# Attention and routed-FFN kernel: order of the rotations, place of two sums, order of transfers, first high parts

**Profile.** How to read it: one execution, slowest core, us unless ns; L and a number is a source line. 1 busy time by engine, 2 the same in 40 slices (tenths; PEclk the granted TensorE clock), 3 DMA queues, 4 the chain that set the end, 5 groups by cost and what they waited for, 6 DMA issues and landing times.

```text
span 1140.1 us, 21210 instructions
## 1 busy us (share of the span) xinstructions
PE 1055.6 (93%) x6960; PEld 664.6 (58%) x6960; DVE 879.4 (77%) x2018; ACT 556.4 (49%) x819; POOL 754.0 (66%) x408
## 2 busy tenths in 40 slices
PE   3889996799999999999999999999999999999997
PEld 3889995445555555655465546555555555555454
DVE  7999987778776877787778777877777777868633
ACT  4645543545454545444444444455444544445544
POOL 3456635577765676767676767766777676768764
PEclk9989999799999999999999999999999999999999
DMA  5543236232134212421242123312422141212100
GB/s 197 184 149 103 102 97 209 80 100 67 26 93 95 75 39 56 130 74 37 56 129 74 38 56 111 88 42 56 111 72 59 47 121 58 72 38 57 38 2 19
DMA packets 62119, 92.85 MB, mean 81 GB/s; under 512 B 23266, under 2 KB 41060, under 8 KB 61548
## 3 DMA queue, kind: packets, MB, share of 16 engines
q1 hardware_dynamic: 62060, 92.16, 28.5%
HBM read 47.57 MB, written 16.78 MB: 56 GB/s over the span
## 4 chain that ended last, share of the span: by engine, by line
PE 46%; DVE 13%; issue 13%; POOL 7%; DMA 2%; ACT 2%; SPq 1%; POOLq 0%; DVEq 0%; ACTq 0%
PE a_bank_s L1360 12%; PE a_bank_o L1383 10%; PE a_bank_f L1286 6%; DVE a_scanned L1146 6%; PE a_bank_d L1396 4%; PE a_bank_m L1329 3%; PE a_bank_s L1370 3%; PE a_bank_f L110 3%; POOL a_psum L961 3%; DVE kept_work L1116 2%; PE a_bank_f L1274 2%; POOL a_q L936 2%; ACT kept_qs L1066 2%; POOL a_ol L946 2%; DVE a_bank_d L1165 1%
## 5 line engine op out<-in xcount | busy, mean ns | idle before, releaser
L1146 DVE CUSTOM_DVE_ANT_0 a_scanned<-a_bank_m,a_alibi 128x512 bf16<-128x512 f32 x502 | 325.7, 686 | 184.4 <-PE a_bank_m L1329 181.0
L1066 ACT ACTIVATE kept_qs<-a_bank_s 128x1024 f32<-128x1024 f32 x256 | 262.2, 1024 | 360.2 <-PE a_bank_s L1370 360.1
L957 POOL TENSOR_TENSOR a_psum<-kept_qs 128x1024 f32<-128x1024 f32 x64 | 153.1, 2392 | 254.0 <-PE a_bank_d L1396 136.6
L961 POOL TENSOR_TENSOR a_psum<-a_psum,kept_qs 128x1024 f32<-128x1024 f32 x126 | 303.6, 2410 | 15.4 <-ACT kept_qs L1066 7.9
L1383 PE MATMUL a_bank_o<-kept_qs,a_v 128*64 128x512 f32 x1024 | 251.4, 606 | 0.1
L1360 PE MATMUL a_bank_s<-a_q,a_k 64*128 64x512 f32 x1536 | 241.2, 418 | 2.0 <-ACT kept_qs L1066 0.9
L1360 PEld LDWEIGHTS a_bank_s<-a_q,a_k 64*128 64x128 f32 x1536 | 128.5, 185 | 123.2 <-issue 71.6
L1383 PEld LDWEIGHTS a_bank_o<-kept_qs,a_v 128*64 128x64 f32 x1024 | 62.7, 136 | 117.0 <-issue 108.2
L1329 PE MATMUL a_bank_m<-a_k,a_q 64*128 64x512 f32 x502 | 106.1, 417 | 19.7 <-DVE a_mx L1146 16.8
L1116 DVE TENSOR_TENSOR kept_work<-kept_work 128x512 f32<-128x512 f32 x62 | 103.8, 1675 | 3.5 <-DMA kept_work<-a_qsin 3.5
L1370 PE MATMUL a_bank_s<-a_qrow,a_krow 64*128 64x512 f32 x512 | 101.7, 392 | 2.0 <-DMA a_qrow<-a_nml 2.0
(11 more groups left out here) (199 smaller groups left out, 1723.5 us busy)
## 6 DMA issues: line engine op xcount, KB each, us to landing
a_alibi<-in_alibi SPq DMA_DIRECT2D x32, 512.0 KB, 3.7
kept_work<-a_qsin SPq DMA_DIRECT2D x124, 128.0 KB, 2.3
kept_xT<-scratch_xt SPq DMA_DIRECT2D x16, 512.0 KB, 5.4
kept_xT<-scratch_xt SPq DMA_DIRECT2D x32, 256.0 KB, 6.2
kept_qs<-in_x SPq DMA_DIRECT2D x8, 512.0 KB, 4.1
scratch_xt<-kept_outs SPq DMA_DIRECT2D x8, 512.0 KB, 4.6
scratch_xt<-xTl SPq DMA_DIRECT2D x8, 512.0 KB, 5.3
scratch_res<-kept_acc SPq DMA_DIRECT2D x8, 512.0 KB, 3.1
```

What stands on the lines that cost most here:

```text
L957: pool.tensor_tensor(psum[:], p[:, 0], p[:, 1], ALU.add).then_inc(psum_done, 1)
L961: pool.tensor_tensor(psum[:], psum[:], p[:, kt], ALU.add).then_inc(psum_done, 1)
L1066: act.activation(p[:, kt], bank_s[:], ACT.Exp).then_inc(exp_done, 1)
L1146: dve.tensor_tensor_reduce(out=scanned[:, j], in0=bank[:, j], in1=alibi[:, g % 2, i // TT, j], scale=1.0, scalar=LOWEST, op0=ALU.add, op1= ...
```

**Timings so far.**

| what | value |
|---|---|
| median of 3 runs | 1139.36 us (1138.7 to 1141.05) |
| profiled execution: own time | 1141.94 us |
| profiled execution: span of its records | 1140.1 us |
| TensorE busy | 1055.6 us, 93% |
| VectorE busy | 879.4 us, 77% |
| GpSimd busy | 754.0 us, 66% |
| ScalarE busy | 556.4 us, 49% |
| chain that ended last | TensorE 46%, VectorE 13%, issue 13%, GpSimd 7% |
| granted TensorE clock, mean | 0.986 |

**Reference program.**

```python
xn = layernorm(x)                                  # x: (8, 512, 256)
q = (xn @ Wq).reshape(b, l, 16, 64)                # 16 heads; k and v have 4, each used by 4 query heads
q = q * cos + rotate_half(q) * sin                 # the rotation
k = k * cos + rotate_half(k) * sin
attn = q @ k.T / 8 + slopes * rel                  # 512 x 512 per head, slopes * (key - query)
out = softmax(attn) @ v
x = x + out @ Wo + routed_ffn(xn)                  # the FFN half is phase one of the kernel
```

**Modification.** Each line below is one of these: in group 2 the two key rotations stand one behind each of the first two scans, where both stood before the first; the second half of group 2's query sum and of the key sum go from VectorE to GpSimd; the sums of group 3 and the query rotations stand a unit later in most groups; the sync queue issues the maxima's row and the query swap ahead of the loads of `xT` and of the slopes; and at the start of phase two VectorE copies the first high parts that DMAs brought, takes its first rotations behind two scans, and the copies of the first key and slope rows are all ScalarE's.

```diff
@@ start of phase two, sync queue @@
-        for n, done in enumerate((hi_in, lo_in)):
-            at = slice(2 * n, 2 * n + 2)
-            sp.dma_start(k[:, at].bitcast(F32), kept.ks[:, at].bitcast(F32)).then_inc(done[0], 16)
-            sp.dma_start(q[:, 0, at].bitcast(F32), kept.qs[:, 0, at].bitcast(F32)).then_inc(done[1], 16)
+        sp.dma_start(k[:, 1:4].bitcast(F32), kept.ks[:, 1:4].bitcast(F32)).then_inc(lo_in[0], 16)
+        sp.dma_start(q[:, 0, 2:4].bitcast(F32), kept.qs[:, 0, 2:4].bitcast(F32)).then_inc(lo_in[1], 16)
         load_alibi(1)
...
         place_max(0, 0)
-        load_alibi(2)
         swap_queries(2)
         for g in (2, 3):
             place_v(0, g)
+        load_alibi(2)
@@ body of the sync queue @@
+                if not (is_last(b) and g == KV - 1):
+                    place_max(s + 1, (g + 1) % KV)
+                if projects(b, g):
+                    swap_queries(s + 3)
                 if g == 0 and not is_last(b):
                     sp.wait_ge(q_mm, 2 * (s + 4))
                     load_xt(sp, dram, kept, b + 1)
                 if s + 3 < STEPS:
                     load_alibi(s + 3)
-                if not (is_last(b) and g == KV - 1):
-                    place_max(s + 1, (g + 1) % KV)
-                if projects(b, g):
-                    swap_queries(s + 3)
@@ gpsimd @@
+        def sum_queries(f, n):
+            pool.wait_ge(swap_in, SWAP_IN * (f + 1))
+            pool.wait_ge(q_mul, 4 * (f + 1))
+            pool.wait_ge(q_sum, 2 * f + n)
+            pool.tensor_tensor(straight[:, n], straight[:, n], swapped[:, n], ALU.subtract).then_inc(q_sum, 1)
+
+        def sum_keys(b, n):
+            pool.wait_ge(kswap_in, SWAP_IN * (b + 1))
+            pool.wait_ge(k_sum, 2 * b + n)
+            pool.tensor_tensor(kcos[:, n], kcos[:, n], kswapped[:, n], ALU.subtract).then_inc(k_sum, 1)
...
-                    if u == (3 if g == 2 else 2) and rotates(b, g):
+                    if u == 3 and g == 2 and rotates(b, g):
+                        sum_queries(s + 2, 1)
+                    if u == 2 and g == 3 and not is_last(b):
+                        sum_keys(b + 1, 1)
+                    if u == (3 if g >= 2 else 2) and rotates(b, g):
                         lo_queries(s + 2, (g + 2) % KV, 0)
@@ scalar @@
-                    if u == (2 if g == 2 else 1) and rotates(b, g):
+                    if u == (2 if g >= 2 else 1) and rotates(b, g):
                         queries_hi(s + 2, (g + 2) % KV, 0)
@@ vector, start @@
+        dve.tensor_copy(k[:, 0], kept.ks[:, 0].bitcast(F32)).then_inc(hi_set, 1)
+        for m in range(2):
+            dve.tensor_copy(q[:, 0, m], kept.qs[:, 0, m].bitcast(F32)).then_inc(hi_set, 1)
...
-        for n in range(2):
-            turn_queries(1, n)
-        dve.wait_ge(mem_set, 4)
+        dve.wait_ge(mem_set, 1)
         for i in range(UNITS):
-            if i == TT:
+            if i == 2:
+                for n in range(2):
+                    turn_queries(1, n)
+            if i == UNITS - 1:
                 for n in range(2):
                     sum_queries(1, n)
             maxima(0, 0, i, FIRST[i % 2])
@@ vector, body @@
-                    if u == 0 and g == 2 and not is_last(b):
-                        for n in range(2):
-                            turn_keys(b + 1, n)
                     if (m := max_unit(b, g, u)):
                         maxima(*m)
+                    if u in (0, 1) and g == 2 and not is_last(b):
+                        turn_keys(b + 1, u)
...
-                    n = u - (1 if g == 2 else 0)
-                    if n in (0, 1) and rotates(b, g):
+                    n = u - (0, 0, 2, 1)[g]
+                    if n in ((0,) if g == 2 else (0, 1)) and rotates(b, g):
                         sum_queries(s + 2, n)
...
-                    if (g, u) in ((2, 3), (3, 2)) and not is_last(b):
-                        sum_keys(b + 1, g - 2)
-                    n = u - (3 if g % 2 == 1 else 4)
+                    if u == 4 and g == 2 and not is_last(b):
+                        sum_keys(b + 1, 0)
+                    n = u - (5 if g == 2 else 4)
                     if n in (0, 1) and projects(b, g):
                         turn_queries(s + 3, n)
@@ tensor, start @@
-        queries(1)
-        values(0, bank_o)
+        queries(1, 0)
         for i in range(UNITS):
             maxima(0, 0, i, FIRST[i % 2], 1)
             if i == 1:
+                queries(1, 1)
+            if i == 2:
+                values(0, bank_o)
+            if i == 3:
                 values(1, bank_d)
```

More of the change, by code:

```diff
@@ L752, in phase_two @@
     rows_set, late_rows, mem_set = sem("rows_set"), sem("late_rows"), sem("mem_set")
-    alibi_in, hi_in, lo_in = [sem("alibi_in0"), sem("alibi_in1")], [sem("k_hi_in"), sem("q_hi_in")], [sem("k_lo_in"), sem("q_lo_in")]
+    alibi_in, hi_set, lo_in = [sem("alibi_in0"), sem("alibi_in1")], sem("hi_set"), [sem("k_lo_in"), sem("q_lo_in")]
     slopes, keyrows = kept.slopes, kept.swapped[:, 0]
@@ L926, in _ @@
     def _(pool):
+        pool.memset(mx[:], 0.0).then_inc(mem_set, 1)
         pool.memset(krow[:].bitcast(F32), 0.0).then_inc(mem_set, 1)
@@ L930, in _ @@
             if g == 0:
-                pool.memset(mx[:], 0.0).then_inc(mem_set, 1)
                 pool.memset(ones[:], 1.0).then_inc(mem_set, 1)
@@ L1041, in _ @@
         act.wait_ge(kept.slopes_in, 2 * 16)
-        act.wait_ge(mem_set, 2)
-        act.activation(*key_rows_of(1), ACT.Copy).then_inc(rows_set, 1)
-        act.activation(*slope_rows(1, 0), ACT.Copy).then_inc(rows_set, 1)
+        act.wait_ge(mem_set, 3)
+        for j in range(2):
+            act.activation(*key_rows_of(j), ACT.Copy).then_inc(rows_set, 1)
+            act.activation(*slope_rows(j, 0), ACT.Copy).then_inc(rows_set, 1)
         for half in range(2):
@@ L1123, in turn_keys @@
             else:
-                dve.wait_ge(hi_in[0], 16)
+                dve.wait_ge(hi_set, 3)
                 dve.wait_ge(lo_in[0], 16)
@@ L1316, in maxima @@
                 if isinstance(b, int) and b == 0:
-                    pe.wait_ge(hi_in[0], 16)
+                    if n == 0:
+                        pe.wait_ge(hi_set, 1)
+                    else:
+                        pe.wait_ge(lo_in[0], 16)
                 else:
@@ L1321, in maxima @@
                 if isinstance(f, int) and f == 0:
-                    pe.wait_ge(hi_in[1], 16)
+                    pe.wait_ge(hi_set, 2 + m)
                 else:
```

**Estimate beforehand.** TensorE was taken to bound phase two, with 45.7 us of its waits as ceiling; 8 + 1.5 + 2 us, less about 1.5, gave 10 us won: 1129.5 us, 1120 to 1139 in eight of ten cases.

**After the run.** New time over old: 1.0098, so slower.

| | before | after |
|---|---|---|
| median of 4 runs | 1140.20 us | 1151.74 us (1148.79 to 1154.64) |
| profiled execution: own time, span | 1141.94, 1140.1 us | 1154.64, 1152.9 us |
| ratio, 95% interval | | 1.0098 (1.0073 to 1.0123) |

A forecast was written before the change was run, and what follows sets the result against it.

The forecast's parts named there:

- The gain in the steady part: Phase two, mostly group 2: net about 1.2 us a batch, over seven batches 8 us.
- a projection that finds its bank still held: Group 2: second query rotation stands behind an accumulation waiting for TensorE; the projection into that bank may wait about 0.5 us.
- the other transposes: Transposes outside the targeted waits: they wait with VectorE already caught up, so they were left alone; no gain counted.
- the two sums on GpSimd: GpSimd, busy 66%, takes two more per batch, about 3.5 us; its weight sums end early enough before row-sum matmuls.
- The step that failed: Group 2: ending most of TensorE's 0.73 and 0.81 us waits for VectorE, less about 0.5 us for a projection.
- the GpSimd sums delay the roundings behind them in ScalarE's order, so that exponentials start late: ScalarE, with `bank_f` held too: 1 us lost in each of 8 batches beyond gains, 1147 us; slower given 0.12.
- one price for a sum: Group 2: one VectorE sum priced at 2.12 us, handed to GpSimd, where an operation that size took 1.74 us.
- The start: Start of phase two: perhaps 1.5 of the 2.8 us wait for the first high parts.
- the row of the maxima: Sync queue: the row issued ahead of the large loads gives the one 2.0 us wait before maxima matmuls.
- The sum as a whole: Whole kernel: 8 + 1.5 + 2 = 11.5, less about 1.5 for gaps other waits fill: 10 us faster.

**Why the prediction was wrong.**

A kernel 10 us faster was forecast, and one 11 us slower was measured. The main cause is one line: in group 2 the change puts VectorE's first query sum behind the scan of unit 2, one unit later. ScalarE's rounding of that sum stands in its program between the exponentials of units 2 and 3 (in the kernel before and after), so ScalarE stood idle 3.15 us for the sum, the exponential of unit 3 came late, and TensorE waited 2.97 us before the scores of unit 4, once in each of seven batches, with a spell at half the clock beside it. With the rounding alone moved behind the exponential of unit 3, the changed kernel took 1127.9 us and not 1151.7 (the cured kernel below); with the sum alone moved a unit earlier it took 1125.6 us; and the late sum alone, put into the kernel before, made 1164.4 us of 1141.3.

Point by point:

- **The gain in the steady part was sized rightly, in part by luck.** The forecast took 1.2 us a batch from group 2: the waits of 0.73 and 0.81 us for VectorE's scans there, less 0.5 us for a projection that finds its bank still held. In the cured kernel a batch took 114.6 us against 115.9 before, 1.3 us. The two waits did go, and a bank held by the later rotation cost 0.35 us a batch (it was an output matmul that waited). But matmuls behind ScalarE's other work waited about 0.9 us a batch that the forecast did not have, so group 2 by itself won only about 0.2 us by the waits. The rest came from group 3: the forecast left the other transposes alone as waits with VectorE "already caught up", and one of them, the longest, fell from 1.57 to 0.43 us once a batch, because the query rotation had stood ahead of its scan and now stands behind it. That VectorE was relieved by the two sums on GpSimd also holds: putting them back on VectorE cost the changed kernel 7 us by the ratios, 10 us by the times. They take GpSimd 1.27 and 1.75 us a batch, 3.0 us where 3.5 us was forecast.
- **The step that failed** is the one where the forecast added its gain up from group 2's waits for VectorE's scans and took nothing for ScalarE, the other engine that waits for VectorE's results: moving the first query sum a unit later was priced at nothing. It named "the GpSimd sums delay the roundings behind them in ScalarE's order, so that exponentials start late" as the way to a slower kernel, but as an unlikely one, 1 us a batch. The place was right and the cause and the size were not: it was the sum that stayed on VectorE, and it cost 2.97 us of wait and a fall of the clock. The trace of before held the answer. The sum started at 622.93 us and took 2.80 us, and ScalarE's rounding followed at 625.77 us straight behind its exponential, with no time to spare: whatever delayed the sum delayed the exponential behind it. Counted from the transpose of the maxima in the group before, the sum started 2.2 us later in the changed kernel (18.6 against 16.4 us behind transposes at 372.77 and 606.57 us), and ScalarE came to the rounding 0.9 us sooner (18.3 against 19.2 us), which fits the wait of 0.73 us ahead of it that was gone. Together these are the 3.15 us: time won upstream turned into wait here.
- **The length of that sum was not looked at.** The forecast had one price for a sum, a row of 2.12 us. A sum of two operands in SBUF takes 0.68 us where GpSimd is idle, and about 2.8 us where it starts just behind a GpSimd add of 2.4 us, as it did at both places. The Trainium skill, "SBUF — State Buffer", sections "Who interferes with whom" and "Summary: rules for kernel authors", says that a VectorE instruction with two SBUF inputs and a GpSimd operation that reads SBUF exclude each other, and that the second to start waits for the first to end. The trace agrees: the sum ended 0.55 us after the add's end (394.20 against 393.65 us). With 0.68 us in place of 2.83 us the sum would have ended about 1 us after ScalarE came free and not 3.15 us, an estimate from these rows; no run tried it.
- **The start and the row of the maxima** were forecast at 1.5 and 2.0 us. In the kernel with the rounding moved, the second transpose of the phase comes at 227.6 us against 229.0, so 1.4 us were won at the start (in the changed kernel itself 2.4 us, 226.6 us; one execution each). The second interval, which in the kernel before holds the wait for the maxima's row and a fall of the clock, shrank from 119.8 to 114.6 us, 3.9 us more than the steady 1.3: the single wait of 2.0 us, with the fall beside it, was worth about twice its length. The forecast put the cost of the order at nothing, but the loads of `xT` behind it came later: all four kernels with the new order have a wait for `xT` of 1.4 to 2.7 us near 245 us, and the two with the old order have none. In the cured kernel it was 1.8 us, and the first interval (111.4 against 111.5 us) shows none of the steady gain of 1.3 us. That the order on the sync queue did this was not isolated; the kernel before with only its sum moved also lost the wait for the maxima's row, with the old order.
- **The sum as a whole.** Without the new wait, the change is worth 13 us with the rounding moved and 16 us with the sum moved back, against 10 forecast. The long waits then took back all of it and 11 us more.

The clock has its part. In the changed kernel the granted clock fell from the 2.4 GHz level to that of 1.2 GHz beside each of the seven long waits, for about 3 to 7 us, and matmuls in those stretches took up to 1.7 times as long. The Trainium skill, "TensorE: Matmul & The Clock Gate", Part 1, describes these two levels, and that idleness brings the lower one. The trace agrees for these seven waits; but in the kernel before with the late sum, one wait of 3.01 us had no fall behind it. How far the fall, and how far the wait alone, made up the loss can only be estimated. In the changed kernel the batches with a fall twice as long took 1.2 us more (118.5 to 118.6 against 117.3 to 117.4 us), so a short fall cost about 1.2 us and a long one about 2.5 us; that leaves about 1.5 us a batch for the wait itself over the 114.6 us of the cured kernel. For seven waits, four short falls and three long ones this gives some 10.5 and 12 us of the 24 us between the two kernels, so about half each. In the kernel before with the late sum the same reading gives about 2 us for a wait and 1.1 us for a short fall.

**What to carry to other kernels.**

Before an operation is moved on one engine, follow every reader of its result, and look at what stands behind that reader in its own engine's order: a small rounding that waits can hold up the exponential behind it, which is on TensorE's path. The test is one row: if the reader starts with no idle time straight behind its own last instruction and the producer ended just then, the slack is nil, and what a move by one unit delays comes out as wait. A wait removed ahead of the reader brings it there sooner and makes this wait longer. If a gain does not come, look for a new line in the table of waits before giving up the change; here the repair was to move one rounding by a unit, and it turned 11 us lost into 13 us won.

**What the runs showed that was not expected.**

- VectorE's sum of two SBUF operands of 128x512 f32 took 0.68 us with GpSimd idle and 2.80 to 2.85 us when started 0.12 us behind a GpSimd add of 2.4 us. On GpSimd the sum of a query half takes 1.27 us, and that of a key half 1.75 us, with a VectorE sum still running when it starts.
- Waits of nearly the same length differed in the clock: seven of 2.74 to 2.97 us in the changed kernel all had a fall beside them, one of 3.01 us in the kernel before with the late sum had none. A fall also stands beside the 2.0 us wait for the maxima's row in the kernel before. The length of the wait alone did not decide it.
- Nearly half of the time that TensorE waited at transposes of the maxima before (7 of the 24 waits, 11 of 24.1 us) was the one wait in group 3 that the forecast left out.
